# The first expert layer issued one item ahead, behind Gelu instead of the multiplication, in a convolution, attention and mixture-of-experts kernel

## The chip, the cores and the metric

One core of a Trainium2 chip (trn2). The metric is the device time of one launch in microseconds (us), lower is better. Each time is the median of several runs; one further execution was profiled, and its time is named where it is used.

## The reference, cut

Eight images of 64 channels and 56 x 56 pixels go through three blocks, each with a residual:

```python
x = x + conv3x3(gn(x), weight * A_w) * sigmoid(conv3x3(relu(conv3x3(gn(x), se_w1)), se_w2))
t = tokens(x)                                   # (8, 3136, 64)
t = t + linear_attention(layernorm(t))          # 4 heads of 32; softmax of k over the tokens
t = t + moe(layernorm(t))
def moe(tokens):                                # 8 experts, the best 2 with their weights
    combine = top2_softmax_weights(tokens @ router_w.T)
    out = tokens
    for e in range(8):
        h = gelu(tokens @ w1[e] + b1[e])
        out = out + combine[:, e:e+1] * (h @ w2[e] + b2[e])
```

All eight experts are computed for every token; the combine weight is zero for those not chosen.

## The kernel before

The kernel is a software pipeline over images, written by hand for each engine: in one round TensorE, ScalarE, VectorE, GpSimd and the DMA queue of SyncE each run a fixed list of steps for three images at once, `c` (convolution), `a` (attention and router) and `m` (experts), which are neighbouring images. There are ten rounds; in six of them all three images are there, in the seventh with experts there is no `c`, in the last only `m`. Order and waits are in the code: each engine works through its own list in order and waits on semaphores, and no scheduler moves anything.

The 3136 tokens of an image lie as two halves of 1568 on the 128 partitions (64 channels each). A half has four chunks of 392 tokens. The experts of an image are done chunk by chunk, `experts(m, ck)` for ck 0 to 3, with other stages' work of the same round between the items (`between`): ck 0 carries the token transposes and key products of attention, ck 1 the folding of attention's small matrices (and on ScalarE the copies of the next image), ck 2 attention's output, ck 3 the centring of the next tokens for their layer norm, and the turning of the routing weights.

A chunk has eight items j: four pairs of experts p = j // 2, for the two halves h = j % 2. An item is:

- first layer: two matmuls of 128 x 392 in fp16 (a high and a low part of the weights) into the PSUM bank `pz[j % 2]` (line 1301);
- Gelu on ScalarE from `pz[j % 2]` into the SBUF buffer `hid[j % 2]` (line 607);
- spread: four matmuls of 128 x 98 (line 1308) that copy the two experts' routing weights over 128 partitions, into the PSUM bank `pw[j % 2]`;
- multiplication on VectorE of `pw` and `hid` into `hg[j % 4]` (line 980).

After the second item of each pair but the first, `second` adds the second layer of the pair before (fp32 matmuls, line 1281) into the output bank; the last pair is done by `finish`, or within the next chunk (`before`). In front of each item's first layer TensorE waits for `hg_ready` of the item two back (line 1299). That one wait covers three things: `pz` is read, `pw` is read, and `hid` is free, since the multiplication comes after Gelu.

Of the kernel before, what the change touches and what calls it, by code (L numbers as in the profile page):

```python
# [38 lines left out]
ALU = mybir.AluOpType  # L39
ACT = mybir.ActivationFunctionType  # L40
# [4 lines left out]
P = 2 * C  # L45
PW = W + 2
HALF = HW // 2
NCK = 4
CK = HALF // NCK
CROWS = CK // W  # L50
TL = 98
# [10 lines left out]
NP = E // 2  # L62
# [26 lines left out]
def columns(pack, name=None):  # L89

    first = 0
    for other, n in pack:
        if other == name:
            return slice(first, first + n)
        first += n
    return first
# [37 lines left out]
def build(nc, x, conv_pack, pack, pack16, out):  # L134
    with ExitStack() as ctx:
        def sb(name, shape, dt=F32):
            return ctx.enter_context(nc.sbuf_tensor(name, shape, dt))

        def bank(name):
            return ctx.enter_context(nc.psum_tensor(name, [P, 512], F32))  # L140

        def sem(name):
            return ctx.enter_context(nc.semaphore(name))
# [26 lines left out]
        sel_sb = all16[:, columns(PACK16, "sel")].rearrange("p (q n k) -> p q n k", q=NQ, n=NP)  # L170
# [11 lines left out]
        w1_16 = sb("w1_16", [P, 2, NP, 2 * FF], F16)  # L182
# [31 lines left out]
        split2 = [sb(f"split2_{i}", [P, HW], F16) for i in range(2)]  # L214
# [20 lines left out]
        comb = sb("comb", [TL, NT, 4, E], F16)  # L235
        combT = [sb(f"combT{i}", [P, 2, CK], F16) for i in range(2)]

        hid = [sb(f"hid{i}", [P, CK]) for i in range(2)]
        hg = [sb(f"hg{i}", [P, CK]) for i in range(4)]

        drop, drop_t, bias_row = hid[0][:, 0:P], hid[0][:, P:2 * P], hid[1][:, 0:P]
# [5 lines left out]
        pz = [bank("pz0"), bank("pz1")]  # L247
# [73 lines left out]
        h_mm = sem("h_mm")  # L321
        h_act = sem("h_act")
        b_mm = sem("b_mm")
        hg_ready = sem("hg_ready")
# [7 lines left out]
        pw = [pb, pc[1]]  # L332
# [173 lines left out]
        def _(act):  # L506
            s = nc.scalar
# [90 lines left out]
            def hidden(m, ck, between={}):  # L598
                for j in range(2 * NP):
                    if j in between:  # L600
                        between[j]()
                    if m is None:
                        continue
                    n = (m.n * NCK + ck) * 2 * NP + j

                    act.wait_ge(h_mm, n + 1)
                    s.activation(hid[j % 2][:], pz[j % 2][:, 0:CK], ACT.Gelu,  # L607
                                 scale=1.0 / (TS * WS)).then_inc(h_act, 1)

            def body(c, a, m):  # L610
                def when(image, step, *args):

                    return lambda: step(*args) if image is not None else None

                first, last = range(0, HG), range(HG, NCK)
                hidden(m, 0, {1: when(a, lambda: ln_turn(a.n * 2, 0, split1, [0])),
                              2: when(a, lambda: ln_turn(a.n * 2, 0, split1, [1])),
                              3: when(a, lambda: ln_high(a.n * 2, last)),
                              5: when(a, lambda: ln_turn(a.n * 2, 0, split1, [2])),
                              6: when(a, lambda: ln_turn(a.n * 2, 0, split1, [3]))})  # L620
                if a is not None:
                    exp_keys(a)
                hidden(m, 1, {2 + k: when(c, split_image, c, k) for k in range(NCK)})
                hidden(m, 2, {3: when(a, attention_out, a, first), 5: when(a, attention_out, a, last)})
                if a is not None:
# [35 lines left out]
        def _(dve):  # L661
            v = nc.vector
# [306 lines left out]
            def experts(m, ck, between={}):  # L969
                for j in range(2 * NP):  # L970
                    if j in between:
                        between[j]()
                    if m is None:
                        continue
                    n = (m.n * NCK + ck) * 2 * NP + j

                    dve.wait_ge(h_act, n + 1)

                    dve.wait_ge(b_mm, n + 1)
                    v.tensor_tensor(hg[j % 4][:], pw[j % 2][:, 0:CK], hid[j % 2][:], ALU.mult).then_inc(hg_ready, 1)  # L980

            def body(c, a, m):
                def when(image, step, *args):
# [50 lines left out]
        def _(pe):  # L1034
            mm = nc.tensor.matmul
# [250 lines left out]
            def experts(m, ck, between={}, before=None):  # L1286

                for j in range(2 * NP):  # L1290
                    if j in between:
                        between[j]()
                    if m is None:
                        continue
                    p, h = j // 2, j % 2
                    o = h * HALF + ck * CK
                    if ck > 0 or j >= 2:

                        pe.wait_ge(hg_ready, (m.n * NCK + ck) * 2 * NP + j - 1)
                    for part in range(2):  # L1300
                        last = mm(pz[j % 2][:, 0:CK], w1_16[:, part, p, :], split2[m.par][:, o:o + CK],  # L1301
                                  start=(part == 0), stop=(part == 1))
                    last.then_inc(h_mm, 1)
                    if ck == 0 and j == 0:

                        pe.wait_ge(ct_done, m.n + 1)
                    for q in range(NQ):
                        last = mm(pw[j % 2][:, q * TL:(q + 1) * TL], sel_sb[:, q, p, :],  # L1308
                                  combT[m.par][:, h, ck * TL:(ck + 1) * TL], start=True, stop=True)
                    last.then_inc(b_mm, 1)  # L1310
                    if h == 1 and p > 0:
                        second(m, ck, p - 1)
                    elif h == 1 and before is not None:
                        second(m, before, NP - 1)
# [157 lines left out]
```

## Time and profile before

| | |
|---|---|
| median of 3 runs | 793.64 us (789.62, 793.64, 794.49) |
| the profiled execution, its own time | 794.34 us, span 792.6 us |
| mean granted TensorE clock | 0.938 of full speed |
| TensorE matmul busy | 663.0 us, 84% of the span |
| VectorE, ScalarE, GpSimd busy | 501.4, 425.9 and 242.4 us |

The span is the time from the first to the last instruction. A busy share of TensorE is no measure of its load by itself, as the ends of matmuls are modelled and overlap. The rounds with all three images repeat almost exactly, so one of them, from 302 to 389 us, can be read for all six.

### The profile page before, as it was taken

To read this page: it belongs to the slowest core of one execution; us is meant where nothing else is said; L and a number is where in the kernel's file an instruction comes from. 1 tells how busy PE (TensorE), PEld (TensorE's weight loads), DVE (VectorE), ACT (ScalarE), POOL (GpSimd) and SP (SyncE) were. 2 spreads that over 40 slices of the span, in tenths; PEclk is the share of its full clock that TensorE was granted. 3 is DMA by queue.
4 is the path that set the end of the run, shared out by engine and by line. 5 is a ranking of instruction groups with operands and counts; after the bars stand their busy time and mean duration, and the time that the engine had idled before them with its cause. 6 is when DMAs were issued, how large, how long until landed. Compare 5 with 4: busy or idle time off the path is not lost.

```text
span 792.6 us, 17364 instructions
## 1 busy us (share of the span) xinstructions
PE 663.0 (84%) x7032; PEld 409.7 (52%) x7032; DVE 501.4 (63%) x1178; ACT 425.9 (54%) x761; POOL 242.4 (31%) x382
## 2 busy tenths in 40 slices
PE   0766796799889997899889997999889988994695
PEld 0444564465546554556546554556546554653342
DVE  6655256675677567765767576765787567355653
ACT  1233463665566656566466545676466556654442
POOL 1142523332351424243241325152343235022000
PEclk9985698799999999999989999999999999996798
DMA  6350205010501214120500232120511000100001
GB/s 178 88 125 1 45 7 124 1 33 13 122 8 43 44 39 93 41 45 3 128 21 22 45 77 53 41 45 6 125 41 29 18 7 2 43 1 1 19 24 41
DMA packets 6511, 36.48 MB, mean 46 GB/s; under 512 B 1248, under 2 KB 1824, under 8 KB 5536
## 3 DMA queue, kind: packets, MB, share of 16 engines
q1 hardware_dynamic: 5152, 28.96, 16.3%
q0 software_dynamic: 1280, 6.42, 3.5%
q8 instruction: 55, 0.90, 0.5%
q14 instruction: 24, 0.20, 0.1%
HBM read 21.19 MB, written 6.42 MB: 35 GB/s over the span
## 4 chain that ended last, share of the span: by engine, by line
PE 56%; DVE 18%; ACT 12%; POOL 6%; issue 5%; DMA 2%; SPq 0%; DVEq 0%; ACTq 0%; POOLq 0%
PE pz L1301 9%; PE py L1281 6%; PE pt L1156 5%; PE pc L1281 5%; PE pc L1110 4%; PE pc L1144 4%; ACT split L565 4%; PE pt L1071 3%; PE pb L1207 2%; DVE hg L980 2%; DVE ss L830 2%; ACT L607 2%; PE pc L1308 2%; PE pt L1247 2%; ACT hid L607 2%
## 5 line engine op out<-in xcount | busy, mean ns | idle before, releaser
L607 ACT ACTIVATE hid<-pz 128x392 f32<-128x392 f32 x256 | 126.3, 500 | 114.5 <-PE pz L1301 113.3
L1301 PE MATMUL pz<-split,w 128*128 128x392 f16 x512 | 132.2, 341 | 32.5 <-DVE hg L980 25.2
L457 POOL TENSOR_TENSOR split_tok<-xln,split_tok 98x512 f16<-98x512 f32 x64 | 78.0, 1244 | 132.1 <-ACT split_tok L556 132.1
L980 DVE TENSOR_TENSOR hg<-pb,hid 128x392 f32<-128x392 f32 x128 | 72.2, 564 | 49.9 <-ACT hid L607 47.4
L438 POOL TENSOR_TENSOR xp<-xf,xp 64x784 f16<-64x784 f32 x30 | 48.1, 1633 | 148.4 <-ACT xp L514 148.4
L980 DVE TENSOR_TENSOR hg<-pc,hid 128x392 f32<-128x392 f32 x128 | 72.0, 563 | 28.0 <-ACT hid L607 27.7
L1301 PEld LDWEIGHTS pz<-split,w 128*128 128x128 f16 x512 | 36.6, 100 | 88.5 <-DVE hg L980 57.1
L450 POOL TENSOR_TENSOR res<-res,cg 128x392 f32<-128x392 f32 x32 | 31.5, 1015 | 110.4 <-DVE cg L920 110.4
L1281 PE MATMUL pc<-hg,all 128*64 128x392 f32 x256 | 57.7, 531 | 8.4 <-DVE hg L980 8.4
L575 ACT ACTIVATE expk<-pt 98x512 f32<-98x512 f32 x64 | 37.4, 597 | 49.1 <-PE pt L1156 49.1
L835 DVE TENSOR_TENSOR xln<-xc,root 98x504 f32<-98x504 f32 x64 | 48.8, 798 | 21.5 <-POOL root L477 21.3
L830 DVE TENSOR_REDUCE ss<-sq 98x8 f32<-98x512 f32 x64 | 42.9, 682 | 26.1 <-ACT sq L547 26.1
L1281 PE MATMUL py<-hg,all 128*64 128x392 f32 x256 | 56.3, 519 | 0.4 <-DVE hg L980 0.4
L556 ACT ACTIVATE split_tok<-xln 98x512 f16<-98x512 f32 x64 | 38.9, 635 | 22.2 <-DVE xln L835 22.2
L465 POOL TENSOR_TENSOR t<-ao,res 128x392 f32<-128x392 f32 x32 | 31.9, 1020 | 58.0 <-ACT ao L583 57.9
L1144 PE MATMUL pc<-expk,xln 98*64 98x128 f32 x512 | 44.7, 298 | 4.3 <-ACT expk L575 3.5
L1308 PEld LDWEIGHTS pb<-combT,all 128*128 128x128 f16 x512 | 37.4, 101 | 19.1 <-issue 2.6
L1156 PE MATMUL pt<-wk,split 128*98 128x128 f16 x512 | 44.5, 234 | 3.2 <-DVE wk L886 3.0
L1110 PE MATMUL pc<-xp,wse 128*32 128x392 f16 x768 | 38.1, 341 | 10.3 <-DVE xp L825 10.3
L1308 PEld LDWEIGHTS pc<-combT,all 128*128 128x128 f16 x512 | 36.9, 99 | 18.5 <-issue 1.6
L1308 PE MATMUL pb<-combT,all 128*128 128x98 f16 x512 | 44.4, 211 | 0.0
L1308 PE MATMUL pc<-combT,all 128*128 128x98 f16 x512 | 43.9, 209 | 0.0
(213 smaller groups left out, 1239.3 us busy)
## 6 DMA issues: line engine op xcount, KB each, us to landing
xf<-in_x SPq DMA_DIRECT2D x14, 784.0 KB, 8.1
res<-in_x SPq DMA_DIRECT2D x16, 392.0 KB, 11.1
out_y<-t POOLq DMA_DIRECT2D x16, 392.0 KB, 4.4
xs<-xp SPq DMA_DIRECT2D x8, 420.5 KB, 3.9
xs<-xp SPq DMA_DIRECT2D x8, 413.2 KB, 5.4
zsh<-zt SPq DMA_DIRECT2D x72, 12.7 KB
all<-in_pack SPq DMA_DIRECT2D x1, 907.5 KB, 10.0
xf<-in_x SPq DMA_DIRECT2D x2, 448.0 KB, 6.1
```

The source lines that it names most:

```text
L438: g.tensor_tensor(lo, xv[:, k * XR:(k + 1) * XR, :], lo, ALU.subtract).then_inc(xlo_ready, 1)
L457: g.tensor_tensor(split_tok[:, t, C:P], xln[:, t, :], split_tok[:, t, 0:C], ALU.subtract).then_inc(done, 1)
L607: s.activation(hid[j % 2][:], pz[j % 2][:, 0:CK], ACT.Gelu, scale=1.0 / (TS * WS)).then_inc(h_act, 1)
L830: v.tensor_reduce(ss[:, k * 2 * NQ:(k + 1) * 2 * NQ], sq[k % 2][:], AX.X, ALU.add).then_inc(ln_ss, 1)
L835: v.tensor_tensor(xln[:, t, 1:C], xc[:, t, 1:C], bc(root[:, t], C - 1), ALU.mult).then_inc(ln_norm, 1)
L980: v.tensor_tensor(hg[j % 4][:], pw[j % 2][:, 0:CK], hid[j % 2][:], ALU.mult).then_inc(hg_ready, 1)
L1110: last = mm(pc[st][q * SEP:(q + 1) * SEP, 0:CK], w, src[:, r:r + CROWS, tap % 3:tap % 3 + W], start=(n == 0), stop=(n == PASSES - 1))
L1144: last = mm(pc[0][q % 2 * C:(q % 2 + 1) * C, 0:HID], xln[:, (ck * NQ + q) * 2 + h, :], expk[n % 3][:, q, :], start=(n == 0 and q < 2), sto ...
L1156: last = mm(pt[n % 2][0:TL, q * HID:(q + 1) * HID], split1[:, n * CK + q * TL:n * CK + (q + 1) * TL], wk16[:, part, :], start=(q == 0 and ...
L1281: last = mm(out_y[h][:, 0:CK], w2_sb[:, p, :], hg[(2 * p + h) % 4][:], start=False, stop=(p == NP - 1), skip_group_check=True)
L1301: last = mm(pz[j % 2][:, 0:CK], w1_16[:, part, p, :], split2[m.par][:, o:o + CK], start=(part == 0), stop=(part == 1))
L1308: last = mm(pw[j % 2][:, q * TL:(q + 1) * TL], sel_sb[:, q, p, :], combT[m.par][:, h, ck * TL:(ck + 1) * TL], start=True, stop=True)
```

## The change

The first layer becomes an inner function `first(j)`. It waits for `h_act`, Gelu of the item two back, and no longer for the multiplication. It is called one item ahead: item 0 and item 1 in their own place, and items 2 to 7 from the item before, ahead of that item's spread. The wait for `hg_ready` stays, with the same value, but stands now ahead of the spread alone, whose bank it protects. As Gelu may now run up to three items ahead of the multiplication, `hid` has four buffers instead of two.

```diff
--- before.py
+++ after.py
@@ -235,7 +235,7 @@
         comb = sb("comb", [TL, NT, 4, E], F16)
         combT = [sb(f"combT{i}", [P, 2, CK], F16) for i in range(2)]
 
-        hid = [sb(f"hid{i}", [P, CK]) for i in range(2)]
+        hid = [sb(f"hid{i}", [P, CK]) for i in range(4)]
         hg = [sb(f"hg{i}", [P, CK]) for i in range(4)]
 
         drop, drop_t, bias_row = hid[0][:, 0:P], hid[0][:, P:2 * P], hid[1][:, 0:P]
@@ -604,7 +604,7 @@
                     n = (m.n * NCK + ck) * 2 * NP + j
 
                     act.wait_ge(h_mm, n + 1)
-                    s.activation(hid[j % 2][:], pz[j % 2][:, 0:CK], ACT.Gelu,
+                    s.activation(hid[j % 4][:], pz[j % 2][:, 0:CK], ACT.Gelu,
                                  scale=1.0 / (TS * WS)).then_inc(h_act, 1)
 
             def body(c, a, m):
@@ -977,7 +977,7 @@
                     dve.wait_ge(h_act, n + 1)
 
                     dve.wait_ge(b_mm, n + 1)
-                    v.tensor_tensor(hg[j % 4][:], pw[j % 2][:, 0:CK], hid[j % 2][:], ALU.mult).then_inc(hg_ready, 1)
+                    v.tensor_tensor(hg[j % 4][:], pw[j % 2][:, 0:CK], hid[j % 4][:], ALU.mult).then_inc(hg_ready, 1)
 
             def body(c, a, m):
                 def when(image, step, *args):
@@ -1287,25 +1287,35 @@
 
 
 
+                def first(j):
+                    p, h = j // 2, j % 2
+                    o = h * HALF + ck * CK
+                    if ck > 0 or j >= 2:
+
+                        pe.wait_ge(h_act, (m.n * NCK + ck) * 2 * NP + j - 1)
+                    for part in range(2):
+                        last = mm(pz[h][:, 0:CK], w1_16[:, part, p, :], split2[m.par][:, o:o + CK],
+                                  start=(part == 0), stop=(part == 1))
+                    last.then_inc(h_mm, 1)
+
                 for j in range(2 * NP):
                     if j in between:
                         between[j]()
                     if m is None:
                         continue
                     p, h = j // 2, j % 2
-                    o = h * HALF + ck * CK
+                    if j < 2:
+                        first(j)
+                    if 1 <= j < 2 * NP - 1:
+                        first(j + 1)
                     if ck > 0 or j >= 2:
 
                         pe.wait_ge(hg_ready, (m.n * NCK + ck) * 2 * NP + j - 1)
-                    for part in range(2):
-                        last = mm(pz[j % 2][:, 0:CK], w1_16[:, part, p, :], split2[m.par][:, o:o + CK],
-                                  start=(part == 0), stop=(part == 1))
-                    last.then_inc(h_mm, 1)
                     if ck == 0 and j == 0:
 
                         pe.wait_ge(ct_done, m.n + 1)
                     for q in range(NQ):
-                        last = mm(pw[j % 2][:, q * TL:(q + 1) * TL], sel_sb[:, q, p, :],
+                        last = mm(pw[h][:, q * TL:(q + 1) * TL], sel_sb[:, q, p, :],
                                   combT[m.par][:, h, ck * TL:(ck + 1) * TL], start=True, stop=True)
                     last.then_inc(b_mm, 1)
                     if h == 1 and p > 0:
```

On ScalarE and VectorE the lists of instructions are the same, in the same order. Only TensorE's list changes. In the rows below L1297 of the changed kernel is L1301 of the one before (first layer), and L1318 is L1308 (spread).

TensorE at the start of chunk 1, before; `pz0` and `pz1` are the two banks of the first layer, and L1188 is attention's context product:

```order
L1301 MATMUL pz0<-split2_1,w1_16 128x392 x2
L1308 MATMUL pb<-combT1,all16 128x98 x4
L1301 MATMUL pz1<-split2_1,w1_16 128x392 x2
L1308 MATMUL pc1<-combT1,all16 128x98 x4
L1301 MATMUL pz0<-split2_1,w1_16 128x392 x2
L1308 MATMUL pb<-combT1,all16 128x98 x4
L1188 MATMUL pt0<-wv_sum,g_sb 128x129
L1301 MATMUL pz1<-split2_1,w1_16 128x392 x2
L1308 MATMUL pc1<-combT1,all16 128x98 x4
```

The same place in the changed kernel:

```order
L1297 MATMUL pz0<-split2_1,w1_16 128x392 x2
L1318 MATMUL pb<-combT1,all16 128x98 x4
L1297 MATMUL pz1<-split2_1,w1_16 128x392 x2
L1297 MATMUL pz0<-split2_1,w1_16 128x392 x2
L1318 MATMUL pc1<-combT1,all16 128x98 x4
L1297 MATMUL pz1<-split2_1,w1_16 128x392 x2
L1318 MATMUL pb<-combT1,all16 128x98 x4
L1188 MATMUL pt0<-wv_sum,g_sb 128x129
L1297 MATMUL pz0<-split2_1,w1_16 128x392 x2
L1318 MATMUL pc1<-combT1,all16 128x98 x4
```

From the third first layer on, each stands ahead of the spread of the item before; the third and fourth stand ahead of the context product.

TensorE in chunk 3, before, around the second half of the centring products (L1071 into `pt0` and `pt1`; the first half stands just ahead of these rows):

```order
L1301 MATMUL pz1<-split2_1,w1_16 128x392 x2
L1308 MATMUL pc1<-combT1,all16 128x98 x4
L1301 MATMUL pz0<-split2_1,w1_16 128x392 x2
L1308 MATMUL pb<-combT1,all16 128x98 x4
L1071 MATMUL pt0<-all32,res1 98x128 x4
L1071 MATMUL pt1<-all32,res1 98x128 x4
L1301 MATMUL pz1<-split2_1,w1_16 128x392 x2
L1308 MATMUL pc1<-combT1,all16 128x98 x4
```

The same place in the changed kernel:

```order
L1297 MATMUL pz1<-split2_1,w1_16 128x392 x2
L1297 MATMUL pz0<-split2_1,w1_16 128x392 x2
L1318 MATMUL pc1<-combT1,all16 128x98 x4
L1297 MATMUL pz1<-split2_1,w1_16 128x392 x2
L1318 MATMUL pb<-combT1,all16 128x98 x4
L1071 MATMUL pt0<-all32,res1 98x128 x4
L1071 MATMUL pt1<-all32,res1 98x128 x4
L1297 MATMUL pz0<-split2_1,w1_16 128x392 x2
L1318 MATMUL pc1<-combT1,all16 128x98 x4
```

The first layer of the fourth item (F3) has moved ahead of the centring products, and with it its wait for Gelu.

## Rows read from the trace of the kernel before

**Rows 1.** List of waits: what waited, for what, us in total, times, longest
```profile
PE pz L1301 <- DVE hg L980: 25.2, 28, 7.1
```

**Rows 2.** Timeline, chunk 3: start, duration, engine, instruction [idle before <- releaser]
```profile
306.10 1.95 PE L1071 MATMUL pt<-all,res 128*98 128x128 f32 x16
...
306.63 0.92 ACT L607 ACTIVATE hid<-pz 128x392 f32<-128x392 f32 x2
...
308.77 0.51 PE L1301 MATMUL pz<-split,w 128*128 128x392 f16 x2 [0.72 <-DVE hg L980]
...
310.52 0.51 PE L1301 MATMUL pz<-split,w 128*128 128x392 f16 x2
...
311.74 0.68 DVE L835 TENSOR_TENSOR xln<-xc,root 98x504 f32<-98x504 f32 x1 [1.33 <-POOL root L477]
...
312.41 0.51 ACT L607 ACTIVATE hid<-pz 128x392 f32<-128x392 f32 x1
...
312.79 0.65 ACT L556 ACTIVATE split_tok<-xln 98x512 f16<-98x512 f32 x1
312.82 0.67 DVE L835 TENSOR_TENSOR xln<-xc,root 98x504 f32<-98x504 f32 x1
...
313.58 2.27 POOL L457 TENSOR_TENSOR split_tok<-xln,split_tok 98x512 f16<-98x512 f32 x2 [1.87 <-ACT split_tok L556]
...
315.19 0.69 DVE L843 TENSOR_SCALAR var<-ss 98x16 f32<-98x16 f32 x1
...
316.81 0.56 DVE L980 TENSOR_TENSOR hg<-pc,hid 128x392 f32<-128x392 f32 x1
...
317.42 0.88 PE L1281 MATMUL pc<-hg,all 128*64 128x392 f32 x4 [1.32 <-DVE hg L980]
```

**Rows 3.** Timeline, the other layer norm: a GpSimd subtraction meets a VectorE normalisation
```profile
370.96 1.40 POOL L457 TENSOR_TENSOR split_tok<-xln,split_tok 98x512 f16<-98x512 f32 x1 [12.00 <-ACT split_tok L556]
...
371.26 1.64 DVE L835 TENSOR_TENSOR xln<-xc,root 98x504 f32<-98x504 f32 x1
```

**Rows 4.** Timeline, end of chunk 0: the last multiplication and the last second layer
```profile
329.42 0.55 DVE L980 TENSOR_TENSOR hg<-pc,hid 128x392 f32<-128x392 f32 x1
...
330.25 0.88 PE L1281 MATMUL py<-hg,all 128*64 128x392 f32 x4
```

**Rows 5.** Timeline, start of chunk 1: two Gelu, the image copy, the third first layer
```profile
341.99 0.89 ACT L607 ACTIVATE hid<-pz 128x392 f32<-128x392 f32 x2
...
342.76 0.86 ACT L514 ACTIVATE xp<-xf 128x784 f16<-128x784 f32 x1
...
343.14 0.51 PE L1301 MATMUL pz<-split,w 128*128 128x392 f16 x2 [0.64 <-DVE hg L980]
```

**Rows 6.** Timeline, start of chunk 2: F0, F1 and the first two Gelu
```profile
350.06 0.51 PE L1301 MATMUL pz<-split,w 128*128 128x392 f16 x2
...
350.57 0.49 PE L1301 MATMUL pz<-split,w 128*128 128x392 f16 x2
350.60 1.00 ACT L607 ACTIVATE hid<-pz 128x392 f32<-128x392 f32 x2 [0.92 <-PE pz L1301]
```

**Rows 7.** Timeline, chunk 0 of the last image: F2, and the last second layer
```profile
751.00 0.51 PE L1301 MATMUL pz<-split,w 128*128 128x392 f16 x2 [0.51 <-DVE hg L980]
...
757.38 0.88 PE L1281 MATMUL py<-hg,all 128*64 128x392 f32 x4 [0.21 <-DVE hg L980]
```

**Rows 8.** Timeline, chunk 3 of the seventh image: F2 after the router on VectorE
```profile
739.17 0.83 PE L1301 MATMUL pz<-split,w 128*128 128x392 f16 x2 [7.10 <-DVE hg L980]
```

**Rows 9.** Chain, the same table load in three rounds; then one stretch (last: PEclk, DMA, GB/s)
```profile
303.06 1.25 ACT L607
...
389.62 1.25 ACT L607
...
478.16 1.25 ACT L607
...
404.00:406.00 2.00, 2.00 (x11) 0.79 (x12) 0.40 (x1) 0.00 (x0) 1.45 (x8) 0.50 0.00 0
```

## The prediction, made before the changed kernel ran

> Names used below: F0 to F7 are the first layers of the eight items of a chunk on TensorE (two matmuls each), S the four small matmuls that spread the routing weights, P0 to P3 the second layers of the four pairs, G the Gelu on ScalarE, M the multiplication on VectorE. Times are microseconds.
>
> **What bounds the kernel now.** I read the chain that ended last first: over most of the span it runs through TensorE, but it leaves it at fixed places of every round. Then the list of waits, for TensorE's own idle time before F: 25.2 in 28 waits, all for M [rows 1]. This is the prize that the change aims at, and the question is how much of it lies on the path. So I read the timeline of one round (302 to 389) chunk by chunk, and then the end of the program.
>
> Chunk 3 is not bound by TensorE. VectorE waits 1.33 for GpSimd's square root, starts at 311.74, and from there works without a gap to the end of M7 at 316.81 + 0.56 = 317.37; P3 starts at 317.42, after 1.32 of rest, so a release costs 0.05 [rows 2]. F3's wait of 0.72 at 308.77 lies in front of all this. In chunk 0 TensorE waits for ScalarE before the key products and meets M7 at its end [rows 4]. In chunk 1 it waits for M0 (0.64) [rows 5]. In chunk 2 nothing waits: F1 follows F0 by 0.51, that is F 0.34 and S 0.17 back to back [rows 6], and the chain there is TensorE alone. The last image runs with nothing between the items; it has the wait for M0 (0.51) and one at the chunk's end (0.21) [rows 7].
>
> **The change part by part.** No instruction is added or removed on VectorE and ScalarE, and their order is the same; the two further buffers cost only space. TensorE gets one wait more per item. A wait already met costs nothing visible: F1 has one today and still starts 0.51 after F0 [rows 6]. What moves: F of item j+1 stands ahead of S of item j, except F1; and F asks for G two items back where it asked for M. The rest of the queue (S, P, other stages' matmuls) now stands behind that wait for G.
>
> *Chunk 2, a new stall.* F2 now stands right behind F1 and asks for G0. G0 starts 0.54 after F0, at 350.60, and takes half a microsecond (two in 1.00), so F2 can start at 350.60 + 0.50 + 0.05 = 351.15. F0, S0 and F1 are through at 350.57 + 0.34 = 350.91 [rows 6]. Before, S1 and the preceding chunk's P3 covered that time. Loss 0.24, on the path. Later F are not late: each G has a P or another stage's product before it is asked for.
>
> *Chunk 1.* F2 starts at G0's end, 341.99 + 0.50 + 0.05 = 342.54, instead of 343.14. With S1, F3 and S2 behind it (0.17 + 0.34 + 0.17, and F2's own 0.34) TensorE is through S2 at 343.56; before, it was at 343.14 + 0.51 = 343.65 and had F3 still to do. Ahead by 0.09 + 0.34 = 0.43. But F4 asks for G2, which stands behind a copy of the next image on ScalarE (342.76, 0.86 long, the next one starting 0.11 before its end as the two Gelu in 0.89 do), so G2 runs from 343.51 to 344.01 [rows 5], about 0.21 after TensorE wants it. Gain 0.22. So chunks 1 and 2 together give nothing.
>
> *Chunk 0.* F3 fits into the hole before the key products, 0.33 of work moved into a wait. It comes back only at the end: P3, at 330.25 today, could start 0.33 earlier less 0.06 for small new waits, but M7 ends at 329.42 + 0.55 = 329.97, some 0.06 later by the same delays [rows 4]. With 0.05 for the release P3 starts at about 330.09. Gain 0.16; both ends 0 and 0.28.
>
> *Chunk 3.* The new order is: two groups of centring products, F1, F2, S1, F3, S2, the other two groups. F3 asks for G1, which ScalarE does after two groups of copies and squares; G1 starts at 306.63 and ends at 307.13 [rows 2]. TensorE rests over 1.2 there and the second centring products, at 306.10 today [rows 2], start at 307.18 + 0.51 = 307.69, 1.6 late. They take 1.95, F4 starts at 309.64, and M3 is still done before 311.74. So nothing of the old 0.72 is gained and nothing lost: the end stays at VectorE's run from 311.74.
>
> One thing can shorten that run. G5, at 312.41 today, holds back ScalarE's copy of the first normalised rows to 312.79, though they are ready at 311.74 + 0.68 = 312.42. In the new order F4 starts at 309.64 and S3 and P0 follow; F, S and P0 take 1.75, as from 308.77 to 310.52 today. So F5 starts at 311.39 and G5 ends 0.54 + 0.50 later, near 312.43; the copy starts 0.33 sooner, and so may GpSimd's subtraction (313.58, 2.27 long, to 315.85). And VectorE's small scale of the variance takes 0.69 from 315.19, to 315.88, 0.03 after GpSimd ends [rows 2]: it waits for GpSimd. Taken at its word this gives 0.33 a round.
>
> But GpSimd cannot use it all. The second normalisation on VectorE reads two SBUF operands and lasts from 312.82 to 313.49 [rows 2]. Elsewhere the same two instructions meet and hold each other up: a normalisation takes 1.64 where its like in rows 2 takes 0.67, and a subtraction 1.40 where rows 2 have two in 2.27 [rows 3]. So GpSimd starts at 313.49 at best, 0.09 earlier. I take 0.10, with ends 0 and 0.33. The Trainium skill says the same (page SBUF — State Buffer, section Who interferes with whom): a VectorE instruction with two SBUF inputs contends with a GpSimd instruction that reads SBUF, and the later one blocks; by that rule the six full rounds give 0.6 here, without it 2.0, and the rows of the trace agree with the rule.
>
> *Sum.* A full round: 0.10 + 0.16 + 0.22 - 0.24 = 0.24; six of them 1.4. The seventh (no next image): chunk 0 0.16, chunk 1 0.43 since no image copy delays G2, chunk 2 -0.24, and in chunk 3 F2 and F3 move into the 7.10 that TensorE waits for the router at 739.17 [rows 8], worth one F at half clock; I take 0.55, with ends 0 and 1.4 (the clock could also rise sooner). Together 0.9. The last image: F2's wait for M0 stands in chunks 0, 1 and 3 (0.51 of rest, and 0.17 in which the model still shows the last matmul as busy: 0.68), the wait before P3 in 0, 2 and 3 (0.21, with 0.07 of that kind 0.28) [rows 7], 2.9 in all. Instead there are 0.24 in four chunks for G0, as in chunk 2 above, 0.09 in three for G2, which starts 0.54 after the late F2, and 0.33 before P3 in three, since F7 no longer stands between S6 and S7: 2.2. Gain about 0.6. In all 1.4 + 0.9 + 0.6 = 2.9, so the profiled execution of 794.34 becomes 791.4. It lies 0.7 above the median of 793.64; I set the forecast between, at 791.0.
>
> **The rivals.**
> *TensorE is the bound throughout.* Then all 25.2 goes: 769.1. For it: TensorE is the busiest engine. The Trainium skill (page Perfetto Trace Analysis, section Optimization Strategy) says to find the gaps of the most contended engine and what blocks them, and by that rule this change is the right one. Against it: over 7 of the 25.2 is the router wait [rows 8], and the waits in chunk 3 end ahead of a VectorE run that starts when GpSimd lets it. Chance 0.08, with anything down to 785.
>
> *The centring products come too late (slower).* F3's wait in chunk 3 holds them 1.6 in each of six rounds. If their sums were on the path, this costs 9.6 and the time is about 803 after the small gains. It decides when the squares are not ready as VectorE gets to them at 313.49 [rows 2]; by my working they are ready near 311.6, so 1.9 more would be needed. Chance 0.08.
>
> *TensorE's clock.* In one round in three the clock falls to half right after the rest at the end of chunk 3 (0.50 granted at 404 to 406, which is 1.2 of 2.4 GHz), and such a round lasts 478.16 - 389.62 = 88.54 where its neighbour lasts 86.56 [rows 9]. The new order gathers the rest in this stretch into fewer, longer pieces, of about the same sum. With a fall in every round, four more: 791.4 + 7.9 = 799.3, chance 0.10. With none: 787.4, chance 0.12.
>
> *GpSimd and VectorE don't hold each other up.* 1.4 more: 790.0; within the forecast's own range.
>
> **How the numbers follow.** The forecast with its bounds (788 to 794.5) has 0.62, fewer falls of the clock 0.12, more 0.10, the two rivals beyond 0.08 each. Leaving out the outer two and a little of the clock's tails gives 784.5 to 798.5. About 1% is what a measurement of this kernel can tell from no change, 7.9 here: faster by more has the first rival and the low tail, 0.12; slower by more the second and the high tail, 0.10; the rest, 0.78, is the same.
>
> **What would show it.** In the new profile: F2 of chunk 2 should wait 0.2 to 0.3 for Gelu, where nothing waited; F3 of chunk 3 over a microsecond, with the second centring products 1.6 later in the round; VectorE's run at the end of chunk 3 still starting on GpSimd's square root, with P3 after it; GpSimd's subtraction not before the end of the second normalisation. TensorE's waits for M before F should be gone, and waits for G should hold about as much. I am wrong if a full round gets shorter or longer by over a microsecond with the clock at its upper level, or if the number of rounds with a fall changes.

## The result, and the profile after

| | before | after |
|---|---|---|
| median | 791.17 us (13 runs, 789.62 to 794.49) | 787.89 us (13 runs, 785.73 to 789.93) |
| ratio | | 0.9943, 95% interval 0.9928 to 0.9958 |
| profiled execution, own time | 794.34 us, span 792.6 us | 786.21 us, span 784.4 us |
| mean granted clock | 0.938 | 0.944 |

The gain is 0.6%, 4.5 us by the ratio (3.3 to 5.7 by its interval): under the 1% that the prediction took as the bound of "the same". The page of the changed kernel, busy time of the engines:

```profile
PE 663.3 (85%) x7032; PEld 405.9 (52%) x7032; DVE 500.4 (64%) x1178; ACT 422.3 (54%) x761; POOL 242.9 (31%) x382
```

Nothing was added to any engine. The list of waits, TensorE's rows for F, S and P into `pc` (columns as in [rows 1]):

```profile
PE pz L1297 <- ACT hid L607: 14.7, 19, 4.7
...
PE pc L1281 <- DVE hg L980: 9.0, 8, 1.4
...
PE pc L1318 <- DVE hg L980: 3.3, 7, 0.8
```

The 25.2 of [rows 1] are gone from F. Waits for Gelu (14.7) and for the spread's bank (3.3) stand in their place; P's 9.0 were 8.4. So 7.2 less idle time is named in front of F and S, and still the time fell by less than that.

Chunk 3 of the same round, the timeline (to be laid beside [rows 2]; this round stands 2.5 earlier in the span):

```profile
304.68 0.51 PE L1297 MATMUL pz<-split,w 128*128 128x392 f16 x2 [1.12 <-ACT hid L607]
...
305.20 1.95 PE L1071 MATMUL pt<-all,res 128*98 128x128 f32 x16
...
309.21 0.68 DVE L835 TENSOR_TENSOR xln<-xc,root 98x504 f32<-98x504 f32 x1 [0.88 <-POOL root L477]
...
309.99 0.63 ACT L556 ACTIVATE split_tok<-xln 98x512 f16<-98x512 f32 x1 [0.23 <-DVE xln L835]
310.29 0.67 DVE L835 TENSOR_TENSOR xln<-xc,root 98x504 f32<-98x504 f32 x1
...
310.76 2.33 POOL L457 TENSOR_TENSOR split_tok<-xln,split_tok 98x512 f16<-98x512 f32 x2 [1.58 <-ACT split_tok L556]
...
312.66 0.47 DVE L843 TENSOR_SCALAR var<-ss 98x16 f32<-98x16 f32 x1
...
314.06 0.55 DVE L980 TENSOR_TENSOR hg<-pc,hid 128x392 f32<-128x392 f32 x1
...
314.67 0.88 PE L1281 MATMUL pc<-hg,all 128*64 128x392 f32 x4 [1.43 <-DVE hg L980]
```

F3 waits 1.12 for Gelu where it waited 0.72 for the multiplication, and the second centring products stand at 305.20. VectorE's run still starts on GpSimd's square root. From there to P3 it was 317.42 - 311.74 = 5.68, and is 314.67 - 309.21 = 5.46. That is the whole gain of chunk 3, and it sits in one row: the scale of the variance (L843) takes 0.47 instead of 0.69, since GpSimd's subtraction ends sooner after the first normalisation (313.09 - 309.21 = 3.88, before 315.85 - 311.74 = 4.11).

Chunks 0, 1 and 2, the last P3 of chunk 0, F2 of chunk 1, and the start of chunk 2 with its Gelu:

```profile
327.33 0.88 PE L1281 MATMUL py<-hg,all 128*64 128x392 f32 x4
...
339.63 0.51 PE L1297 MATMUL pz<-split,w 128*128 128x392 f16 x2 [0.21 <-ACT hid L607]
...
346.94 0.51 PE L1297 MATMUL pz<-split,w 128*128 128x392 f16 x2
...
347.46 1.08 PE L1297 MATMUL pz<-split,w 128*128 128x392 f16 x4
...
347.48 1.59 ACT L607 ACTIVATE hid<-pz 128x392 f32<-128x392 f32 x3 [1.33 <-PE pz L1297]
```

F1 and F2 of chunk 2 are one group of four matmuls; four take 0.83 where they run back to back, here they take 1.08, so F2 has lost about 0.25 to G0. From F0 to attention's product behind S2 (L1237) it was 352.59 - 350.06 = 2.53 and is 350.07 - 346.94 = 3.13, with one first layer (0.34) more in it: the loss lies here and not at the chunk's end.

ScalarE's table loads mark the rounds (one in chunk 3, one in chunk 1):

```profile
300.50 1.28 ACT L607 ACT_TABLE_LOAD   x1
...
337.78 1.28 ACT L607 ACT_TABLE_LOAD   x1
...
386.72 1.28 ACT L607 ACT_TABLE_LOAD   x1
```

A round without a fall of the clock takes 86.22 (386.72 - 300.50); before it was 389.62 - 303.06 = 86.56 [rows 9]. By part: chunk 3 -0.22, chunk 0 -0.17 (12.83 to 12.66 from one P3 to the next), chunk 1 -0.21, chunk 2 +0.27, together -0.33.

The seventh image, F2 and S2 of chunk 3 (against [rows 8]), and the windows in which the clock rises again:

```profile
730.11 0.83 PE L1297 MATMUL pz<-split,w 128*128 128x392 f16 x2 [4.74 <-ACT hid L607]
...
732.80 0.51 PE L1318 MATMUL pb<-combT,all 128*128 128x98 f16 x4 [0.87 <-DVE hg L980]
```

```profile
735.00:737.00 2.00, 2.00 (x9) 0.44 (x8) 0.00 (x0) 0.00 (x0) 0.00 (x0) 0.50 0.00 0
737.00:739.00 2.00, 2.00 (x19) 1.09 (x18) 1.13 (x2) 0.99 (x2) 0.00 (x0) 0.86 0.00 0
```

TensorE does F2 and F3 in the router's shadow, at the lower clock level. Behind the router wait, which ends 9.22 after F0 in both (S2 at 732.80, F2 at 739.17 before), four first layers are left where six were. The granted clock leaves 0.50 while TensorE is in F6 (737.30); before, it was in F5 (744.33). The list behind the wait, from the product with `tokid` (L1272) over P1 to P2:

```profile
734.22 0.54 PE L1272 MATMUL pc<-split,tokid 128*64 128x392 f16 x2
...
737.30 0.63 PE L1297 MATMUL pz<-split,w 128*128 128x392 f16 x2
...
738.03 0.88 PE L1281 MATMUL pc<-hg,all 128*64 128x392 f32 x4
...
739.98 0.88 PE L1281 MATMUL pc<-hg,all 128*64 128x392 f32 x4
```

The same places in the kernel before:

```profile
741.24 0.54 PE L1272 MATMUL pc<-split,tokid 128*64 128x392 f16 x2
...
744.33 0.70 PE L1301 MATMUL pz<-split,w 128*128 128x392 f16 x2
...
745.13 0.88 PE L1281 MATMUL pc<-hg,all 128*64 128x392 f32 x4
...
747.41 0.88 PE L1281 MATMUL pc<-hg,all 128*64 128x392 f32 x4
```

From F0 of chunk 3 to F0 of the last image it was 749.31 - 729.95 = 19.36 and is 741.89 - 723.58 = 18.31. Of the 1.05, 0.65 lie between the end of the wait and L1272 (2.07 to 1.42), where one first layer fewer stands at half the clock; 0.08 from there to P1 (3.89 to 3.81), where the lists are the same and the clock rises; and 0.33 from P1 to P2 (2.28 to 1.95), where one first layer fewer stands at the full clock.

What is left of the difference is the clock, and the start. One full round, 559.18 to 646.75, still has a fall, behind the rest in front of P3; the timeline, and then the windows around it (the granted clock is the third number from the end):

```profile
573.36 1.25 PE L1281 MATMUL pc<-hg,all 128*64 128x392 f32 x4 [1.43 <-DVE hg L980]
```

```profile
572.00:574.00 2.00, 0.64 (x4) 0.20 (x4) 1.23 (x4) 0.00 (x0) 1.30 (x6) 0.93 0.00 0
574.00:576.00 2.00, 2.00 (x15) 1.11 (x14) 0.57 (x1) 0.00 (x0) 1.35 (x7) 0.50 0.04 8
576.00:578.00 2.00, 1.98 (x21) 1.44 (x18) 1.16 (x2) 1.70 (x4) 0.00 (x0) 0.72 0.00 0
```

It costs 1.3. The profiled execution of before has two falls, 2.0 and 1.3. Of the 8.2 between the two spans, 2.0 are that difference, 2.2 come ahead of the first full round's chunk 3 (216.33 to 214.12), a stretch that differs by more than this between executions of one kernel (below), and 4.0 from the work behind it.

### The profile page after: what moved, and what is told of

Same layout as the page of the kernel before. It is cut to its first block, busy times and chain, and to the rows that moved or that the text cites. A ratio compares the mean times of both kernels' runs of the same rounds, so it can differ in the third digit from the quotient of the medians.

```text
span 784.4 us, 17364 instructions
## 1 busy us (share of the span) xinstructions
PE 663.3 (85%) x7032; PEld 405.9 (52%) x7032; DVE 500.4 (64%) x1178; ACT 422.3 (54%) x761; POOL 242.9 (31%) x382
## 4 chain that ended last, share of the span: by engine, by line
PE 59%; DVE 16%; ACT 13%; issue 4%; POOL 4%; DMA 2%; SPq 0%; DVEq 0%; ACTq 0%; POOLq 0%
PE pz L1297 9%; PE py L1281 6%; PE pc L1281 5%; PE pt L1156 5%; PE pc L1110 4%; PE pc L1144 4%; PE pt L1071 4%; ACT split L565 4%; ACT hid L607 3%; PE pb L1207 2%; PE pc L1318 2%; ACT L607 2%; PE pt L1247 2%; PE pb L1318 2%; DVE ss L830 2%
## 5 line engine op out<-in xcount | busy, mean ns | idle before, releaser
L607 ACT ACTIVATE hid<-pz 128x392 f32<-128x392 f32 x256 | 122.7, 503 | 71.4 <-PE pz L1297 69.1
L1297 PE MATMUL pz<-split,w 128*128 128x392 f16 x512 | 129.7, 340 | 23.2 <-ACT hid L607 14.7
L1297 PEld LDWEIGHTS pz<-split,w 128*128 128x128 f16 x512 | 35.6, 99 | 86.6 <-ACT hid L607 53.0
L1318 PEld LDWEIGHTS pb<-combT,all 128*128 128x128 f16 x512 | 36.8, 100 | 19.8 <-DVE hg L980 1.6
L1318 PE MATMUL pc<-combT,all 128*128 128x98 f16 x512 | 43.6, 208 | 3.3 <-DVE hg L980 3.3
L1318 PEld LDWEIGHTS pc<-combT,all 128*128 128x128 f16 x512 | 35.2, 99 | 18.9 <-DVE hg L980 5.3
L1318 PE MATMUL pb<-combT,all 128*128 128x98 f16 x512 | 44.1, 210 | 0.9 <-DVE hg L980 0.9
```

What stands on the lines that cost most here:

```text
L607: s.activation(hid[j % 4][:], pz[j % 2][:, 0:CK], ACT.Gelu, scale=1.0 / (TS * WS)).then_inc(h_act, 1)
L1297: last = mm(pz[h][:, 0:CK], w1_16[:, part, p, :], split2[m.par][:, o:o + CK], start=(part == 0), stop=(part == 1))
L1318: last = mm(pw[h][:, q * TL:(q + 1) * TL], sel_sb[:, q, p, :], combT[m.par][:, h, ck * TL:(ck + 1) * TL], start=True, stop=True)
```

## The experiments

The theory: the time is a sum over chunks, and in each chunk TensorE's list alone sets what the new order gains or loses, except chunk 3, whose end is VectorE's run behind GpSimd's square root, into which GpSimd's subtraction reaches. A fall of the clock comes from the rest in front of P3 of chunk 3. The first rivals: the two parts of the change (weaker wait, look-ahead) gain only together, or the buffers carry the gain. "Round" is one without a fall, from the second full one on (the first is some 0.15 longer in nearly every kernel). Where a kernel has inserted lines, its line numbers stand a little higher.

**Chunk 2 in the old order.**

```diff
-                    if j < 2:
+                    if j < 2 or before is not None:
                         first(j)
-                    if 1 <= j < 2 * NP - 1:
+                    if before is None and 1 <= j < 2 * NP - 1:
                         first(j + 1)
```

> The changed kernel, but chunk 2 (the one chunk that takes the last pair of the chunk before into itself) keeps the old order of first layers; they still wait for Gelu only. Theory (the look-ahead's stall at F2 costs chunk 2 about 0.27 us and nothing else there does): chunk 2 from its F0 to the centring products goes from 10.07 back to 9.80 us, a full round at full clock from 86.23 to 85.96 us, eight chunks give 2.2 us, median near 785.7. Rival (the 0.27 us comes from the end of the chunk, where the two spreads now stand together, or from the extra wait): chunk 2 stays near 10.07 and the median near 787.9.

Measured: 785.41 (ratio 0.9913, 0.9893 to 0.9934). The timeline:

```profile
301.49 1.28 ACT L607 ACT_TABLE_LOAD   x1
...
387.44 1.28 ACT L607 ACT_TABLE_LOAD   x1
```

The round is 85.95, 0.27 below the changed kernel's: undoing the order in chunk 2 gives back the whole loss of chunk 2. That it is F2's wait for G0 is read from the rows above; the run takes the whole order of the chunk back.

**The weaker wait alone, no look-ahead.**

```diff
-                    if j < 2:
-                        first(j)
-                    if 1 <= j < 2 * NP - 1:
-                        first(j + 1)
+                    first(j)
```

> The old order of TensorE throughout; only the wait of the first layer is for Gelu, and the wait for the multiplication stands ahead of the spread. Four buffers. Theory (the gain comes from F2 no longer waiting for the multiplication; the order adds a little in chunk 0 and takes some away in chunks 1 and 2): chunk 1 (F0 to F0) goes to about 8.40 us (8.74 before, 8.53 with the look-ahead), chunk 2 stays at 9.80, chunk 0 stays at the 23.28 us of before from P3 to the next table load, chunk 3 gains up to 0.2 us. A full round takes about 86.0 us, the median is near 786, faster than the changed kernel. Rival (the look-ahead is what gains): a round of 86.5 us and a median near 791.

Measured: 787.62 (ratio 0.9941, 0.992 to 0.9961), plain rounds of 85.98, two rounds with a fall. In a round, chunks 3 and 0 take 37.43 (from the table load of chunk 3 to that of chunk 1; before 37.67, changed kernel 37.28), the rest 48.55 (before 48.88, changed kernel 48.94). So the wait for Gelu gains by itself, and the look-ahead adds 0.15 in chunks 3 and 0 and costs 0.39 in the rest. The round was as expected. The median is 1.6 above what was expected, and why is not shown: the profiled execution, with both falls, took 785.57. Within a round the weaker wait alone is 0.24 shorter than the whole change; the medians of the two are alike.

**The look-ahead alone, F waiting for the multiplication as before.**

```diff
-                        pe.wait_ge(h_act, (m.n * NCK + ck) * 2 * NP + j - 1)
+                        pe.wait_ge(hg_ready, (m.n * NCK + ck) * 2 * NP + j - 1)
```

> The new order, but the first layer waits for the multiplication of the item two back, as before. Theory (in the new order that wait stands ahead of the spread, so that spread, multiplication and first layer follow one another): F2, F3, F4 and F6 each rest 0.6 to 0.8 us in chunks without other work between, some 2.3 us more in chunk 1, 0.6 us more in chunk 2, 1 to 2 us in chunks 0 and 3; the time is 815 to 840 us. Rival (the place in the order gains, and which semaphore is waited for hardly matters): within 3 us of the changed kernel, near 788.

Measured: 872.61 in one execution, worse than any expectation. The list of waits:

```profile
PE pz L1297 <- DVE hg L980: 87.6, 99, 7.4
```

Here a wait that was met in time stands ahead of the spread that the next multiplication needs: 99 waits instead of the 28 of [rows 1]. Rounds take about 95.8 (416.91 - 321.11 from table load to table load), 9.3 more. I had priced a wait per pair; the rows show them in most items. Without the weaker wait the look-ahead is a loss.

**Half of GpSimd's subtraction left out**, in the first two groups of the full rounds (half of these low parts is then not computed).

```diff
-                    g.tensor_tensor(split_tok[:, t, C:P], xln[:, t, :], split_tok[:, t, 0:C], ALU.subtract
+                    g.tensor_tensor(split_tok[:, t, C:C + n], xln[:, t, 0:n], split_tok[:, t, 0:n], ALU.subtract
...
-                    ln_low(c.n * 2, ln_lo, range(0, HG))
+                    ln_low(c.n * 2, ln_lo, range(0, HG), C // 2 if c.n else C)
```

> The changed kernel, but in chunk 3 of the six full rounds GpSimd subtracts only 32 of the 64 channels of the first two groups (the other low parts keep old values): its two instructions get about half as long. Theory (VectorE's scale of the variance at line 843 waits for GpSimd's subtraction to end): the scale drops from 0.47 to 0.17 us, P3 of chunk 3 starts 0.3 us sooner after VectorE's first normalisation, and a full round at full clock takes about 85.9 us instead of 86.23. Rival (the scale waits for its own input or for something else on VectorE): it still takes about 0.47 us, and the round stays at 86.2 us.

Measured: 784.66 in one execution, rounds of 85.92. The timeline of chunk 3:

```profile
309.91 0.68 DVE L835 TENSOR_TENSOR xln<-xc,root 98x504 f32<-98x504 f32 x1 [0.87 <-POOL root L477]
...
311.46 0.73 POOL L457 TENSOR_TENSOR split_tok<-xln,split_tok 98x256 f16<-98x256 f32 x1 [1.58 <-ACT split_tok L556]
...
313.36 0.18 DVE L843 TENSOR_SCALAR var<-ss 98x16 f32<-98x16 f32 x1
...
315.08 0.88 PE L1281 MATMUL pc<-hg,all 128*64 128x392 f32 x4 [1.14 <-DVE hg L980]
```

With GpSimd done in time the scale takes 0.18, and P3 stands 5.17 behind the first normalisation instead of 5.46. GpSimd is on this path through that one small row.

**Look-ahead in chunks 0 and 3 only**, the weaker wait everywhere.

```diff
-                    if j < 2:
+                    if j < 2 or ck in (1, 2):
                         first(j)
-                    if 1 <= j < 2 * NP - 1:
+                    if ck in (0, 3) and 1 <= j < 2 * NP - 1:
                         first(j + 1)
```

> The look-ahead only in chunks 0 and 3; in chunks 1 and 2 the order of before with the wait for Gelu. My theory (terms add up chunk by chunk, and each chunk's time depends on its own order alone): chunks 3 and 0 as in e1 (37.27), the rest as in e2 (48.55), so a full round of 85.82 where e1 had 85.96, and a median 0.6 to 1.0 below e1, near 784.7 against a kernel before near 792 (ratio about 0.991). Rival (the look-ahead in chunk 1 is needed for what follows it): a round of 85.96 or more.

Measured: 785.05 (interval of the ratio 0.9879 to 0.9921), rounds of 85.82 to 85.84. The parts add up as written. The median is only 0.4 below the kernel with chunk 2 alone undone; its profiled execution has one fall, that of the other none.

**The same, with M6 of chunk 3 ahead of the second square root's first steps on VectorE.**

```diff
-                               6: when(c, lambda: (ln_sum(L, 3), guess_root(c, 1)))})
+                               6: when(c, lambda: ln_sum(L, 3)), 7: when(c, lambda: guess_root(c, 1))})
```

> As b1, and on VectorE the multiplication M6 of chunk 3 stands ahead of the first steps of the second square root. No work is left out. My theory (GpSimd's subtraction is paid on VectorE's run at the end of chunk 3 through the scale of the variance, which takes 0.47 while GpSimd works and 0.17 when it is done): the scale starts after GpSimd's end and takes 0.17 to 0.18, M7 ends 0.30 sooner, P3 of chunk 3 stands 5.16 after the first normalisation instead of 5.46, and a round takes 85.5 to 85.7 (the root's result for chunk 0 comes 0.18 later, which may give some back). Rival (the scale is slow for its own shape, not for GpSimd): the scale still takes 0.47, and the round stays within 0.05 of b1's.

Measured: 778.67 (ratio 0.9821, 0.9796 to 0.9846), rounds of 85.40 to 85.42: the best version. The timeline of chunk 3:

```profile
305.13 0.68 DVE L835 TENSOR_TENSOR xln<-xc,root 98x504 f32<-98x504 f32 x1 [0.86 <-POOL root L477]
...
306.68 2.34 POOL L457 TENSOR_TENSOR split_tok<-xln,split_tok 98x512 f16<-98x512 f32 x2 [1.58 <-ACT split_tok L556]
...
308.45 0.56 DVE L980 TENSOR_TENSOR hg<-pb,hid 128x392 f32<-128x392 f32 x1
308.93 0.17 DVE L843 TENSOR_SCALAR var<-ss 98x16 f32<-98x16 f32 x1
...
309.55 0.57 DVE L980 TENSOR_TENSOR hg<-pc,hid 128x392 f32<-128x392 f32 x1
...
310.17 0.88 PE L1281 MATMUL pc<-hg,all 128*64 128x392 f32 x4 [1.01 <-DVE hg L980]
```

The same instruction, with the same shape, takes 0.17 where only 0.09 of GpSimd's subtraction is left as it starts (306.68 + 2.34 = 309.02): the rival (slow for its own shape) is out. P3 stands 5.04 behind the first normalisation, 0.42 sooner. I had expected 0.30: the other 0.12 come from the start of M6, 0.59 behind the start of the reduction ahead of it (307.86), where the small scale stood 0.72 behind it in the run before this. The median fell by 6.4, more than the 2.5 of six rounds; of the profiled spans, one fall (1.3) and the stretch behind the last chunk-1 table load (1.1) make another 2.4, and the rest is ahead of the first full round, where two executions of this kernel differ by 3.5 (below).

**Two Gelu buffers again**, ScalarE waiting for the multiplication of the item two back.

```diff
-        hid = [sb(f"hid{i}", [P, CK]) for i in range(4)]
+        hid = [sb(f"hid{i}", [P, CK]) for i in range(2)]
...
+                    if n >= 2:
+                        act.wait_ge(hg_ready, n - 1)
```

> The changed kernel with two Gelu buffers again: ScalarE waits, ahead of each Gelu, for the multiplication of the item two back. My theory (the gain comes from TensorE's wait, the buffers are only needed to make it legal in the worst case): a Gelu is rarely ready more than two items ahead of its multiplication, except where VectorE runs a layer norm between two items; a round within 0.3 of the changed kernel's 86.23, the median within 1.5. Rival (the buffers carry the gain): back to before, a round of 86.55 or more.

Measured: 788.83 (ratio 0.9941, 0.9919 to 0.9962), plain rounds of 86.20. The list of waits:

```profile
ACT hid L609 <- DVE hg L982: 22.0, 43, 2.4
```

ScalarE takes over 22.0 of waiting, nearly what TensorE had, and it costs nothing: idle time of an engine off the path. The buffers carry no part of the gain.

**The kernel before, with its two rests in chunk 3 filled** by matmuls that nobody reads (five ahead of F7, six ahead of P3).

```diff
+            def filler(m, ck, h, count):
+                pe.wait_ge(h_act, (m.n * NCK + ck) * 2 * NP + 7 - h)
+                for _ in range(count):
+                    mm(pz[h][:, 0:CK], w1_16[:, 0, 0, :], split2[m.par][:, 0:CK], start=True, stop=True)
```

> The kernel before with matmuls that nobody reads in TensorE's two rests at the end of chunk 3 of the full rounds (five ahead of F7, six ahead of P3; each is half of a first layer, 0.17). Theory (the falls of the clock start from the rest at the end of chunk 3, and nothing else is changed by the filler): no full round of about 88, all of them at 86.5 to 86.7, the median 1 to 3 below the kernel before, its runs closer together. Rival (the falls have another cause): two of the five rounds still near 88, the median as before or above it.

Measured: 789.67 (12 runs, 788.16 to 790.87; ratio 0.9962, 0.9947 to 0.9976). All rounds take 86.56 or 86.57 and none has a fall, with more work and no other change. The rest ahead of P3 is now:

```profile
403.38 0.88 PE L1281 MATMUL pc<-hg,all 128*64 128x392 f32 x4 [0.24 <-DVE hg L980]
```

**The kernel before with the move of M6 alone.**

> The kernel before with one move on VectorE alone: in chunk 3 the multiplication M6 stands ahead of the first steps of the second square root, as in b2. My theory (VectorE's list from the first normalisation to M7 sets the end of chunk 3, whatever TensorE's order): P3 of chunk 3 comes about 0.43 sooner after the first normalisation (there 5.68 before), a full round takes about 86.1 where it took 86.55, and the median is 2.5 to 5 below the kernel before (787 to 790); fewer rounds with a fall of the clock would give the upper part. Rival (in the old order F7 comes too late for M7 to follow at once, so part stays): a round of 86.3 or more, a gain under 2.

Measured: 785.97 (ratio 0.9924, 0.9902 to 0.9946), rounds of 86.09, no fall. The timeline:

```profile
307.97 0.68 DVE L835 TENSOR_TENSOR xln<-xc,root 98x504 f32<-98x504 f32 x1 [1.34 <-POOL root L477]
...
309.80 2.27 POOL L457 TENSOR_TENSOR split_tok<-xln,split_tok 98x512 f16<-98x512 f32 x2 [1.87 <-ACT split_tok L556]
...
311.77 0.34 DVE L843 TENSOR_SCALAR var<-ss 98x16 f32<-98x16 f32 x1
...
313.18 0.88 PE L1281 MATMUL pc<-hg,all 128*64 128x392 f32 x4 [0.85 <-DVE hg L980]
```

5.68 has become 5.21. One move on VectorE, in the old order, gains about 6 us, as much as the whole change or a little more: chunk 3 belongs to VectorE. Six rounds at 0.46 are 2.8 of it; the rest has the size of the two falls, 3.3, that the profiled execution of before had and this one has not.

**The changed kernel with the rest ahead of P3 filled** (six such matmuls).

> The changed kernel with six matmuls that nobody reads (0.17 each) in TensorE's rest of 1.43 ahead of P3 in chunk 3 of the full rounds. Theory (that rest starts the falls of the clock): all full rounds at 86.2 to 86.3, no fall, and a median 1 to 2.5 below the changed kernel's, 785.5 to 787. Rival (a fall needs no such rest): a round near 87.5 among the six, the median as the changed kernel's 787.9.

Measured: 784.72 (ratio 0.9905, 0.9886 to 0.9925), rounds of 86.22 to 86.24, no fall:

```profile
314.27 1.17 PE L1289 MATMUL pz<-split,w 128*128 128x392 f16 x6
315.77 0.88 PE L1281 MATMUL pc<-hg,all 128*64 128x392 f32 x4 [0.33 <-DVE hg L980]
```

The gain over the changed kernel is 0.4% by the ratios, 3 us, more than the 1 to 2.5 expected.

**A second profiled execution of the changed kernel, and of the best one.**

> A second profiled execution of the changed kernel. My theory (the full round without a fall of the clock repeats, how many rounds fall does not): plain rounds of 86.2 to 86.25; the number of rounds near 87.5 is between 0 and 3 and need not be the one of the first profile.

Measured: 787.95, plain rounds of 86.23 to 86.24, two falls (472.92 to 560.49, and the last stretch).

> A second profiled execution of b2. My theory: full rounds of 85.4 again and no fall of the clock in them; the stretch ahead of the first full round, 210.88 in the first profile, is longer by 1 to 4, since its clock pattern differs from execution to execution, so a time of 777 to 780.

Measured: 779.78, rounds of 85.40 to 85.42, no fall; the first chunk 3 starts its table load at 214.40, in the first execution at 210.88. The windows of the first execution, and of this one:

```profile
48.00:100.00 52.00, 31.74 (x250) 22.47 (x249) 22.95 (x58) 22.85 (x37) 21.41 (x38) 0.70 0.18 37
```

```profile
48.00:100.00 52.00, 34.99 (x235) 24.62 (x234) 22.09 (x57) 21.36 (x34) 21.09 (x37) 0.57 0.16 35
```

The same program was granted 0.70 in the one and 0.57 in the other in this part of the start, and did less of its work there.

Over all these executions (six stretches from the table load of chunk 3 to that of chunk 1 in each; the look-ahead alone is left out):

| executions | rest ahead of P3, chunk 3 | falls |
|---|---|---|
| before; after, twice; chunk 2 old; wait only; two buffers; chunks 0 and 3 | 1.32 to 1.44 | 2; 1, 2; 0; 2; 2; 1: 10 of 42 |
| half subtraction; M6 moved, three times; both with filler | 0.23 to 1.14 | 0 of 36 |

In all ten the granted clock is 1.00 up to 1.5 ahead of P3, and leaves it in this rest or in the first microsecond behind it. So the falls of the clock hang on this rest: taken away with filler alone, they are gone, in 12 of 12 stretches (at 10 in 42 that would be luck in some 4 of 100 cases; the other 24 without a fall changed more than the rest). Which of the stretches falls where the rest is left is open; equal executions differ.

## Why the prediction was right, and where it missed

**The whole.** 787.89 against 791.0, inside the range, and the likeliest case came. Most of the 3.1 is the level before: the forecast took 2.9 from 793.9, between the median of three runs (793.64) and the profiled execution (794.34), where thirteen runs gave 791.17. The gain itself was forecast as 2.9 and came out as 3.3 between the medians, 4.5 by the ratio. Without changes of the clock the traces have 4.1: six rounds 0.33 each (2.0, predicted 1.4), the seventh 1.4 (predicted 0.9), the last image 0.75 (predicted 0.6).

**Chunk 2, right.** +0.27 against 0.24, in the place named, F2 behind G0; undoing it gave 0.27 back.

**Chunk 1, right.** -0.21 against -0.22 in a full round, limited by the image copy ahead of G2. In the seventh, which has no copies, -0.43 as predicted.

**Chunk 0, right.** -0.17 against -0.16.

**Chunk 3, the mechanism right, one term mis-sized.** F3 waits 1.12 for Gelu ("over a microsecond"). The second centring products come 4.70 behind the table load (305.20) instead of 3.07 (the timeline of before has this load at 303.03), 1.6 late as forecast, and nothing waits for them in the end: VectorE's run starts 8.71 behind the load in both. The step that failed is "GpSimd starts at 313.49 at best, 0.09 earlier. I take 0.10". The subtraction did not wait for the second normalisation: it started at 310.76, 0.20 before that ended (310.96), and paid 0.06 (2.33 against 2.27), while the normalisation kept its 0.67. It ends 0.23 sooner, and the scale behind it gave 0.22: midway between the 0.10 and the end of 0.33. By its working of 0.10 the six rounds were 0.7 too low. Half the subtraction and the move of M6 show that this row is the path.
The Trainium skill (page SBUF — State Buffer, section Who interferes with whom) has the later of two such instructions block, and names the scale's operation (tensor_scalar) among those that can contend with GpSimd. The scale agrees: it starts at 312.66 and ends at 313.13, 0.04 after GpSimd (310.76 + 2.33). For the subtraction it would have been 0.20 of blocking; the rows have 0.06, and the measurement decides.

**The seventh round, mis-sized.** Chunk 3 gave 1.05 where I took 0.55, with 1.4 as the other end. I priced F2 and F3 in the router wait as "worth one F at half clock". Two first layers left the list behind the wait: one was worth 0.65 at half the clock, the other, which I had put at nothing, 0.33 at the full one. The earlier rise of the clock, which stood only in the bound, gave 0.08 at its place in the list.

**The waits, partly wrong.** "Waits for G should hold about as much" as the 25.2: they hold 14.7.

**The rivals.** TensorE as the bound throughout (769.1) is out: 25.2 of waits went, and some 4 us came. The move of one instruction on VectorE brought as much. The Trainium skill (page Perfetto Trace Analysis, section Optimization Strategy) says to find what blocks a gap and to make that start sooner or complete faster. The trace agrees there: the move took the rest ahead of P3 from 1.32 to 0.85. The late centring products cost nothing. That GpSimd and VectorE don't hold each other up came out in part: the subtraction lost 0.06, the scale still waits. The clock did move, from two falls to one and two in two executions; by the prediction's own sign, a changed number of rounds with a fall, the first of them speaks against it. The change is small beside the bounds of 0 and 6 that the rivals had, and by the table above not to be told from chance as long as the rest stays. The filled kernel (784.72) puts the "none" case about 3 below the changed one, where the prediction had 4.

## What to carry to other kernels

A list of waits names who ended a wait, not what it is worth: go stage by stage, ask which engine's list ends last there, and price a reordering by that engine's list. A wait moved ahead of other work is a gain only if it is met by then, so weaken the wait before moving it, and move it only in the stages with something to hide in. Then look at the end of each stage for the small instruction that takes several times its usual duration: here a 0.17 scale took 0.69, and one move past it was worth as much as the rebuilt first layer, about half of it in the round and the rest as falls of the clock that stayed away.

## What the runs showed of the hardware that was not expected

- A VectorE scale of 98 x 16 numbers takes 0.17 alone, and 0.69, 0.47 and 0.34 where 0.66, 0.43 and 0.30 of GpSimd's subtraction are left as it starts: it ends 0.03 to 0.04 after GpSimd (315.88, 313.13, and 312.11 with GpSimd ending at 312.07). With 0.09 left it takes 0.17. The multiplication beside them, which reads one operand from PSUM, kept 0.55 to 0.56.
- A GpSimd subtraction that starts 0.20 before the end of a VectorE normalisation loses 0.06, though in [rows 3] a normalisation that starts 0.30 after a subtraction loses about 1.0.
- Matmuls that nobody reads, placed in a rest, made two kernels faster (0.4% each), since the clock's falls behind that rest went away.
